# Message phase of a graph network: two half chunks stacked on the partitions, the scan's mask in PSUM, and a spread table search

## The edit

- A chunk's 26 tiles are handled in 4 steps of up to 8 tiles. Alternate tiles go to the two halves of the 128 partitions for `z`, the clamp, exp, log and the maximum; one such instruction covers twice the edges. W2 and W3 become block-diagonal 128 x 128 matrices, and the softplus values and the edge features two separate tiles.
- The mask holds 16 of the 64 channels and lies in PSUM; a chunk's scan is four scans over 16 x 27 elements that use the same mask.
- Gathers take their indices from the resident table of all sources. A gather waits for the 4 tiles that had its place two chunks before, and messages wait for the gathers of their step.
- One block of the table search runs every fourth step, from step 10 on, instead of seven blocks in each of seven pairs of chunks.
- The phase is written out: no engine loops in it.

```diff
-        spef = [sb(f"spef{q}", [P, KP]) for q in range(2)]
+        soft = [sb(f"soft{q}", [P, K // 2 * P]) for q in range(2)]
+        edge = [sb(f"edge{q}", [P, K // 2 * P]) for q in range(2)]
-        mask = [sb(f"mask1_{q}", [P, C, K + 1]) for q in range(2)]
+        mask = [pb(f"mask1_{q}", [P, BANK]) for q in range(2)]
+        quarters = [slice(n * C // 4, (n + 1) * C // 4) for n in range(4)]
...
# GpSimd
-                if not first:
-                    pool.wait_ge(s.msg_ready, i * PAIR_G + (q - 1) * GROUPS)
-                pool.wait_ge(s.idx1_in[q], 16 * (i + 1))
-                for t in range(K):
-                    nc.gpsimd.indirect_dma_start(g[q][:, t, :], None, d.h1_tab,
-                                                 bass.IndirectOffsetOnAxis(idx[q][:, t:t + 1], 0)).then_inc(arrived, 16)
+            for k in range(CHUNKS):
+                for t in range(SIZES[k]):
+                    if k >= 2 and t % GROUP == 0:
+                        pool.wait_ge(s.msg_ready, GROUP_AT[k - 2] + t // GROUP + 1)
+                    edge_at = STARTS[k] + t
+                    nc.gpsimd.indirect_dma_start(g[k % 2][:, t, :], None, d.h1_tab,
+                                                 bass.IndirectOffsetOnAxis(m.sources[:, edge_at:edge_at + 1], 0)).then_inc(s.gather1_in[k % 2][t // (2 * GROUP)], 16)
...
# TensorE
-                nc.tensor.matmul(z[j % 2][:, 0:n], m.w1h[:, :], rbf[q][:, col:col + n], start=True, stop=True)
+                for h in range(2):
+                    col = h * SIZES[k] // 2 * P + zi * GC
+                    last = nc.tensor.matmul(z[n % 2][h * C:(h + 1) * C, 0:count * P], m.w1h[:, :], rbf[k % 2][:, col:col + count * P], ...)
...
-                for t in range(n):
-                    nc.tensor.matmul(out[:, t, :], spef[q][:, col:col + P], m.w23[:, :], ...)
+                    for r in range(tiles // 2):
+                        nc.tensor.matmul(out[:, at:at + P], soft[k % 2][:, col:col + P], m.w2_twice[:, :], ...)
+                        nc.tensor.matmul(out[:, F0 + at:F0 + at + P], edge[k % 2][:, col:col + P], m.w3_twice[:, :], ...)
...
# ScalarE
-                nc.scalar.copy(mask[q][:, :, 1:], over_channels(m.same[:, bass.ds(k * K, K)]))
+                nc.scalar.copy(mask_of(k)[:, :, 1:], over_channels(m.same[:, STARTS[k]:STARTS[k + 1]], C // 4))
...
# VectorE, end of a chunk
-                    nc.vector.tensor_tensor_scan(flat(run[:, :, :]), flat(mask[q][:, :, :]), flat(msg[:, :, :]), 0.0, ALU.mult, ALU.add)
+                    for part in quarters:
+                        nc.vector.tensor_tensor_scan(flat(run_of(k)[:, part, :]), flat(mask_of(k)), flat(msg_of(k)[:, part, :]), 0.0,
+                                                     ALU.mult, ALU.add).then_inc(s.scan1_ready, 1)
...
# VectorE, order of a step
+            for n in range(len(STEPS)):
+                if n + 1 in SEARCH_AT and SEARCH_AT.index(n + 1) % WB == 0:
+                    if n + 1 == SEARCH_AT[0]:
+                        search_table(nc, dve, s, m)
+                    below_nodes(SEARCH_AT.index(n + 1) // WB)
+                clamp(n)
+                if n:
+                    softplus_max(n - 1)
+                if n >= LAG:
+                    message(n - LAG)
+                if n - 1 in SEARCH_AT:
+                    count_edges(SEARCH_AT.index(n - 1))
```

More of the change, by code:

```diff
@@ L35 @@
 GROUP = 4
-GROUPS = -(-K // GROUP)
-PAIR_G = 2 * GROUPS
+ZGROUPS = -(-(K // 2) // GROUP)
+SIZES = [K] * CHUNKS
+STARTS = [sum(SIZES[:k]) for k in range(CHUNKS + 1)]
+STEPS = [(k, z, min(GROUP, SIZES[k] // 2 - z * GROUP)) for k in range(CHUNKS) for z in range(-(-SIZES[k] // (2 * GROUP)))]
+STEP_AT = [[k for k, _, _ in STEPS].index(c) for c in range(CHUNKS)] + [len(STEPS)]
+GROUP_AT = [sum(-(-n // GROUP) for n in SIZES[:k]) for k in range(CHUNKS + 1)]
 ROW = 496
@@ L43 @@
 TURNS = NB // WB
-LAG = 6
+LAG = 3
 SECTIONS = [(0, 12), (12, 24), (24, 36), (36, 44), (44, NB)]
@@ L49 @@
 SKIP = EDGES_PAD + 1
+SEARCH_AT = [10 + 4 * w for w in range(NB)]
 K2 = 31
@@ L57 @@
 assert EDGES <= EDGES_PAD and NODES < NODES_PAD and RP * RC * ROW == EDGES_PAD
-assert 2 <= LAG < GROUPS
+assert 2 <= LAG < ZGROUPS and K % 2 == 0 and GROUP == 4 and GROUP * P == BANK
 assert K2 * CHUNKS2 == T and CHUNKS2 % 2 == 0 and CB * (K2 + 1) == BANK
-assert CHUNKS % 2 == 0 and ROW < BANK and TURNS * WB == NB and 2 * WB <= PAIR_G and TURNS + 1 < CHUNKS // 2 - 1
+assert STARTS[-1] == T and max(SIZES) <= K and not [n for n in SIZES if n % 2]
+assert ROW < BANK and TURNS * WB == NB
 fp32 = mybir.dt.float32
@@ L98, in quads_of, with groups_of, tiles_arrived @@
     return [u for u, (b0, _) in enumerate(QUADS) if section_of(b0, sections) == n]
-def size(j):
-    return min(GROUP, K - j % GROUPS * GROUP)
+def groups_of(n):
+    k, z, count = STEPS[n]
+    at = [t for t in range(2 * z * GROUP, 2 * (z * GROUP + count), GROUP)]
+    return [(GROUP_AT[k] + t // GROUP, t, min(GROUP, SIZES[k] - t)) for t in at]
+def tiles_arrived(n):
+    k, z, _ = STEPS[n]
+    return sum(2 * c for j, y, c in STEPS if y == z and j <= k and j % 2 == k % 2)
 def over_channels(ap, n=C):
@@ L156, in _ @@
             sp.dma_start(m.early.table_i[1:RP, 0, :], table[0:RP - 1, RC - 1, :]).then_inc(s.table_in, 16)
-            sp.wait_ge(s.w23_zero, 1)
-            sp.dma_start(m.w23[C:2 * C, C:2 * C], d.W3).then_inc(s.w3_in, 16)
+            sp.wait_ge(s.w23_zero, 2)
+            for h in range(2):
+                half = slice(h * C, (h + 1) * C)
+                sp.dma_start(m.w2_twice[half, half], d.W2).then_inc(s.w23_in, 16)
+                sp.dma_start(m.w3_twice[half, half], d.W3).then_inc(s.w23_in, 16)
             h1_rows = d.h1_tab.rearrange("(p b) c -> p b c", b=NB)
@@ L181, in _ @@
             act.dma_start(m.sources[:, :], d.src_rows).then_inc(s.sources_in, 16)
-            act.dma_start(m.w2_raw[:, :], d.W2).then_inc(s.w_in, 16)
-            act.dma_start(m.b1_raw[:, :], d.b1.rearrange("(c o) -> c o", o=1)).then_inc(s.w_in, 16)
+            for h in range(2):
+                act.dma_start(m.b1_raw[h * C:(h + 1) * C, :], d.b1.rearrange("(c o) -> c o", o=1)).then_inc(s.w_in, 16)
             act.dma_start(m.b23_f[:, 0:C], d.b2.unsqueeze(0).to_broadcast([3, C])).then_inc(s.w_in, 16)
@@ L266, in prepare @@
                                                     ALU.mult, ALU.add))
-    for j in range(GROUP):
-        ch.step(nc.vector.tensor_copy(m.bias_rows[:, j * 2 * C:(j + 1) * 2 * C], m.b23_s[:, :]))
+    for h in range(2):
+        ch.step(nc.vector.tensor_copy(m.bias_rows[:, h * GROUP * C:(h + 1) * GROUP * C].rearrange("r (j c) -> r j c", c=C),
+                                      m.b23_s[:, h * C:(h + 1) * C].unsqueeze(1).to_broadcast([3, GROUP, C])))
     dve.wait_ge(s.prepare_dve, ch.n)
@@ L305, in sum_phase @@
         GC = GROUP * P
[L306 to L308 removed]
+        rbf = [sb(f"rbf{q}", [P, K * P]) for q in range(2)]
+        soft = [sb(f"soft{q}", [P, K // 2 * P]) for q in range(2)]
+        edge = [sb(f"edge{q}", [P, K // 2 * P]) for q in range(2)]
         rows = sb("rows1", [P, K, C])
         g = [sb(f"h_src{q}", [P, K, C]) for q in range(2)]
[L311 to L314 removed]
+        msg = sb("msg", [P, C * (K + 1)])
+        run = sb("run", [P, C * (K + 1)])
         zeros = sb("zeros", [P, K // 2 * C])
[L316 to L317 removed]
+        zc = [sb(f"zc{q}", [P, GC]) for q in range(2)]
+        lg = [sb(f"lg{q}", [P, GC]) for q in range(2)]
         below = sb("below", [RP, RC, WB * P], bf16)
@@ L321, in sum_phase @@
         found = [pb(f"found{q}", [P, BANK]) for q in range(2)]
[L322 to L326, removed]
+        z = [pb(f"z{q}", [P, GC]) for q in range(2)]
+        hw = [pb(f"hw{q}", [P, BANK]) for q in range(2)]
+        mask = [pb(f"mask1_{q}", [P, BANK]) for q in range(2)]
+        F0 = GROUP * C
+        tail_ps, link_ps = found[0][0:C, 0:P], found[0][0:C, P:2 * P]
+        carry_ps = found[1][:, 0:C]
         tail_t = sb("tail_t", [C, P])
@@ L330, in sum_phase, with by_channel @@
         tail = sb("tail1", [P, C])
+        quarters = [slice(n * C // 4, (n + 1) * C // 4) for n in range(4)]
+        def by_channel(tile, k, channels=C):
+            wide = SIZES[k] + 1
+            return tile[:, 0:channels * wide].rearrange("p (c t) -> p c t", t=wide)
+        msg_of = lambda k: by_channel(msg, k)
+        run_of = lambda k: by_channel(run, k)
+        mask_of = lambda k: by_channel(mask[k % 2], k, C // 4)
         block = ctx.enter_context(nc.Block())
         s1_rows = d.s1.rearrange("(p t) c -> p t c", t=T)
-        v_halves = d.v.rearrange("(p j t) c -> p j (t c)", j=2 * CHUNKS, t=K // 2)
+        v_rows = d.v.rearrange("(p t) c -> p (t c)", t=T)
@@ L350, in load_sources, with load_rbf @@
[L350 to L354, removed]
+            def load_rbf(k):
+                if k >= 2:
+                    sp.wait_ge(s.z_ready, STEP_AT[k - 1])
```

(259 more changed lines are left out.)

82 lines of the change are left out of this document (28 added, 54 removed).

## The computation

```python
h = jnp.maximum(_layernorm(x), 0.0)
# first layer, per edge:
w = softplus_b05(rbf @ W1 + b1) @ W2 + b2      # rbf: [edges, 128], W1: [128, 64]
m = h[src] * w + (edge_f @ W3 + b3)            # edge_f: [edges, 64]
x = x + segment_sum(m, dst)
# second layer: a softmax over the edges of each node, then a projection
```

## The kernel as it stood

| what | value |
|---|---|
| median time | 4523.1 us |
| profiled execution | 4524.53 us, span 4522.7 us |
| GpSimd busy | 3381.3 us (75%) |
| VectorE busy | 2978.2 us (66%) |
| TensorE matmul busy | 2184.5 us (48%) |
| ScalarE busy | 1840.6 us (41%) |
| granted TensorE clock | 0.683 of full speed, mean |

### Profiler output for the unedited kernel

One profiled execution on the slowest core, in us unless ns is written; L12 is line 12 of the kernel. 1 busy time (PEld: TensorE's weight loads), 2 busy tenths in 40 slices (PEclk: granted clock), 3 DMA queues, 4 the chain that ended last, 5 costly groups with the idle time before them and its releaser, 6 DMA issues. The chain is left out here.

```text
span 4522.7 us, 29511 instructions
## 1 busy us (share of the span) xinstructions
PE 2184.5 (48%) x6865; PEld 1054.9 (23%) x6865; DVE 2978.2 (66%) x4291; ACT 1840.6 (41%) x2197; POOL 3381.3 (75%) x3384
## 2 busy tenths in 40 slices
PE   3777765655565555555552333333333333333335
PEld 1333332222232222222341111111111111111115
DVE  5666655555555555555545777777777777777777
ACT  2333333333333333334223444444444444444442
POOL 5777777777777777777677777777777777777764
PEclk7878877777777777777655666666666666666666
DMA  5445454444445445454213444444444444444432
GB/s 183 138 138 149 141 154 145 142 148 145 147 144 143 147 145 152 138 146 149 78 53 118 156 155 151 160 162 161 162 161 161 162 154 160 156 157 153 153 138 98
DMA packets 183683, 655.98 MB, mean 145 GB/s; under 512 B 71073, under 2 KB 71453, under 8 KB 158256
## 3 DMA queue, kind: packets, MB, share of 16 engines
q1 hardware_dynamic: 74801, 487.97, 31.1%
q0 software_dynamic: 108048, 166.21, 14.6%
q10 hardware_dynamic: 750, 0.93, 0.1%
HBM read 381.01 MB, written 273.87 MB: 145 GB/s over the span
## 5 line engine op out<-in xcount | busy, mean ns | idle before, releaser
L396 POOL DMA_INDIRECT h_src<-h_tab,idx x1612 | 1703.9, 1057 | 519.4 <-issue 484.3
L948 POOL DMA_INDIRECT ah_src<-tab,sources x1612 | 1523.3, 945 | 491.2 <-issue 491.2
L1171 PE MATMUL zb_ps<-ah_src,ident 128*128 128x496 f32 x416 | 403.7, 1061 | 1078.0 <-DMA ah_src<-tab,sources 1078.0
L431 PE MATMUL hw<-w,spef 128*128 128x128 f32 x3224 | 564.8, 327 | 555.5 <-DVE msg L607 554.8
L431 PEld LDWEIGHTS hw<-w,spef 128*128 128x128 f32 x3224 | 480.2, 227 | 979.8 <-issue 655.6
L483 ACT ACTIVATE lg<-zc 64x512 f32<-64x512 f32 x434 | 260.0, 599 | 1101.9 <-DVE zc L581 1091.8
L417 PE MATMUL z<-rbf,w1h 128*64 128x512 f32 x868 | 543.3, 714 | 323.1 <-DVE spef L590 248.4
L604 DVE TENSOR_TENSOR msg<-h_src,hw 128x256 f32<-128x256 f32 x434 | 236.0, 544 | 602.3 <-DMA h_src<-h_tab,idx 598.1
L1078 DVE TENSOR_TENSOR_SCAN mx<-mask,zb_ps 128x512 f32<-128x512 f32 x208 | 253.6, 1219 | 468.1 <-PE zb_ps L1171 452.6
L978 ACT ACTIVATE wt<-wt 128x496 f32<-128x496 f32 x208 | 128.8, 619 | 1015.2 <-DVE wt L1081 1015.1
L581 DVE TENSOR_SCALAR zc<-z,b1h 64x512 f32<-64x512 f32 x434 | 305.6, 704 | 297.7 <-PE z L417 289.8
(11 more groups left out here) (221 smaller groups left out, 3099.0 us busy)
## 6 DMA issues: line engine op xcount, KB each, us to landing
rbf<-in_rbf_t SPq DMA_DIRECT2D x62, 1664.0 KB
s<-rows SPq DMA_DIRECT2D x52, 1984.0 KB, 7.0
maxima<-mx SPq DMA_DIRECT2D x52, 1024.0 KB, 4.3
spef<-in_ef_t SPq DMA_DIRECT2D x62, 832.0 KB, 6.9
v<-zeros SPq DMA_DIRECT2D x62, 832.0 KB
s<-rows SPq DMA_DIRECT2D x62, 832.0 KB, 3.5
vin<-v SPq DMA_DIRECT2D x52, 992.0 KB, 5.0
h_src<-h_tab,idx POOLq DMA_INDIRECT x1612, 2.4
```

Source lines behind the costliest of these rows:

```text
L396: nc.gpsimd.indirect_dma_start(g[q][:, t, :], None, d.h1_tab, bass.IndirectOffsetOnAxis(idx[q][:, t:t + 1], 0)).then_inc(arrived, 16)
L431: nc.tensor.matmul(out[:, t, :], spef[q][:, col:col + P], m.w23[:, :], start=(t == 0), stop=False, skip_group_check=True)
L948: nc.gpsimd.indirect_dma_start(g[k % G2][:, t, :], None, d.tab2, bass.IndirectOffsetOnAxis(m.sources[:, k * K2 + t:k * K2 + t + 1], 0)).th ...
L1171: nc.tensor.matmul(out[:, :, 1:], m.ident[:, :], g[k % G2][:, :, c].rearrange("p t c -> p c t"), start=False, stop=True, skip_group_check= ...
```

## Timing with the edit

The edit saved 3.9% of the run time.

The changed kernel takes 4349.25 us (median, 4347.92 to 4349.54) against 4523.24 us: a ratio of 0.9614, 95% interval 0.9603 to 0.9626, or 174 us less. The profiled execution's span went from 4522.7 to 4346.1 us.

The account below looks back on a forecast made before the run. The prediction took GpSimd's 1612 one-column gathers to bound the kernel where the change acts. From 4523.24 us it took 170 us for gathers held by scans and 5 us for indices and buffer release: 4348 us, range 4332 to 4382.

Parts of the forecast that it names:

- GpSimd bounds the phase, and the other engines have room: Message phase: GpSimd's 1612 gathers set the time; in 600 us it was busy 465, TensorE 337, VectorE 329, ScalarE 224.
- The scan locks GpSimd out of SBUF, and a mask in PSUM ends that: Message phase: one gather per chunk takes about 4.3 us beside VectorE's 3.76 us all-SBUF scan; others take 0.94 us.
- The four scans are only a cost off the path: VectorE's scans in the message phase: an estimated 4 x 1.02 us a chunk instead of 3.76, off the path.
- The outcome named as the strongest adverse one: Message scans: PSUM mask still holds gathers, nothing saved, four scans add about 0.3 us a chunk; some 4545 us; chance slower 0.03.
- 165 to 170 us go with the scans, and 11 to 15 us of the search's preparation stay: Message gathers: of 181 us excess, about 2.7 us a chunk over 62 chunks goes; the search's table preparation, 11 to 15, stays.
- The held gather of about 4.3 us: Message phase: one gather per chunk takes about 4.3 us, ending just after VectorE's 3.76 us scan.
- Resident indices and finer waits save perhaps 5 us: Message phase: direct use of the resident indices and finer buffer release save perhaps 5 us more.
- Stacking and the spread search are worth almost nothing: Message phase: stacking nearly halves VectorE's and ScalarE's passes, but these wait for gathers; the spread search fits TensorE's idle time.

## Afterwards

### Why the prediction was right, and where its steps were not

The main cause, shown: message gathers on GpSimd set the time of the phase, and VectorE's masked scan, with both inputs in SBUF, held one of them up in each of 62 chunks. Of the 181 us by which the gathers exceeded 945 ns each, 176 us lay in the 62 gathers beside a scan. Without that hold their busy time fell from 1703.9 to 1528.9 us, 175.0 us, and the kernel from 4523.24 to 4349.25 us, 174.0 us. The kernel before with only the scan changed (four scans, mask in PSUM) took 4354 us, and its gathers 1528.6 us.

- *GpSimd bounds the phase, and the other engines have room.* Right. In a steady 600 us the work of VectorE fell from 329 to 299 us and that of ScalarE from 224 to 150 while TensorE's rose from 337 to 426 (62 us of it the search's, which now falls into that stretch); the gathers that set the time go on at 0.94 us plus 0.30 of issue.
- *The scan locks GpSimd out of SBUF, and a mask in PSUM ends that.* Right, but not the only way to end it. With the changed kernel's mask back in SBUF and its four scans kept, the time was 4417 us: the memory is worth 66 us there. The Trainium skill, "SBUF — State Buffer", section "Who interferes with whom", says that a VectorE instruction with two SBUF inputs contends with a GpSimd instruction that reads SBUF, and one with at most one SBUF input does not, outside VectorE's two-port modes. For the scans the traces agree: about 1.6 us for a gather held by one of the four scans with two SBUF inputs, 0.94 us beside scans with one.
- *The four scans are only a cost off the path.* This step failed. Their length was near the estimate (3.90 us together, and 4 x 1.02 estimated), but cutting is itself a gain: the kernel before with four SBUF scans ran at 0.9776 of its time, and its gathers lost 99.3 us; only the other 76.0 of the 175 came with the move to PSUM. A scan holds back a gather that begins beside it until it ends, so one of 3.76 us makes a gather last 3.8 us on average; between four scans of 1.04 us gathers get through at about 1.6 us. The outcome named as the strongest adverse one, 4545 us if a PSUM mask still held the gathers back, was wrong for that reason: with its mask back in SBUF the changed kernel took 4417 us. The forecast time does not rest on this step.
- *165 to 170 us go with the scans, and 11 to 15 us of the search's preparation stay.* Slightly off. The mean loss was (1703.9 - 1528.9) / 62 = 2.8 us a chunk and not the 2.7 of the one stretch it was read from, so 175 us went; at 945 ns a gather, 5.6 us stay. The held gather of about 4.3 us that the prediction names for every chunk is one of the longer ones: 61 of the 62 took 3.3 to 4.5 us.
- *Resident indices and finer waits save perhaps 5 us.* Not in the gathers. The last message gather starts at 2048.58 us in the changed kernel and at 2048.96 us in the one with only the scan changed. The waits on messages in the old profile (6.7 us in all) were 22 times the 0.30 us that every gather's issue takes, so nothing was to be had there. The 5 us by which the two kernels' medians differ show at the end of the phase, where GpSimd stands 14.8 us before the node phase's first gather instead of 19.3. The kernel before stood there for 14.6 us, so in these profiles the change to the scan alone made that wait longer, and the rest of the change took it back. The intervals of the two ratios overlap, so this part is not settled.
- *Stacking and the spread search are worth almost nothing.* Right: with neither, the gathers took 1528.6 us.

The predicted 4348 us is the time before less 170 and 5 us. The first of these fell 5 us short of the measured 175, and the second was not found as a gain over the kernel before. That the two nearly cancel, and the forecast lies within 2 us of 4349.25, is luck; that it lies in its range is not.

### What to carry to other kernels

Where GpSimd issues the gathers that set the pace, look at the longest of them on the timeline and at what VectorE does just then; a mean of 1057 ns against a floor of 945 was one instruction in 26 taking four times as long. Cut the VectorE instruction beside it into shorter ones, or give it one input from PSUM. Here cutting helped by itself and needed no PSUM, and a PSUM input took away what was left; a PSUM input without cutting was not tried on this scan. Fewer passes on engines that wait for the gathers bought no time here.

### What the runs showed of the hardware that was not expected

Four back-to-back scans with both inputs in SBUF, 3.90 us together (each record overlaps the next by about 0.08 us), delayed the gathers by 1.1 us a chunk ((1596.2 - 1528.9) / 62), where one scan of 3.76 us delayed them by 2.8: a waiting gather gets in at the boundary between two VectorE instructions. The ends of the long gathers show it. In the kernel before, 61 gathers that began during a scan took over 1.0 us, and each ended 0.75 to 0.76 us after that scan's end. With the changed kernel's mask back in SBUF there were 109, and each ended 0.75 to 0.77 us after the end of the short scan in which it began, although the next scan had usually started by then. In the kernel before, the 36 gathers that had begun ahead of a scan and ran into it took 0.94 to 1.01 us. VectorE's scans hardly became longer (1039 ns each, 1036 with the mask in PSUM).

The hold is not the scan's alone, and it does not need two SBUF inputs. In the changed kernel the table search shows it too (timeline):

```profile
94.28 2.22 DVE L306 TENSOR_TENSOR table<-table_i 104x1984 f32<-104x1984 int32 x1
94.89 2.43 POOL L406 DMA_INDIRECT h_src<-h_tab,sources  x1 [0.30 <-issue]
...
97.57 1.20 DVE L313 CAST table_hi<-table 104x1988 bf16<-104x1988 f32 x1
97.62 1.95 POOL L406 DMA_INDIRECT h_src<-h_tab,sources  x1 [0.30 <-issue]
...
102.17 1.94 DVE L537 TENSOR_SCALAR below<-turn_node,table_first 104x896 bf16<-104x896 f32 x3
102.68 0.99 POOL L406 DMA_INDIRECT h_src<-h_tab,sources  x1 [0.30 <-issue]
...
780.43 0.69 DVE L537 TENSOR_SCALAR below<-turn_node,table_first 104x896 bf16<-104x896 f32 x1
780.62 1.30 POOL L406 DMA_INDIRECT h_src<-h_tab,sources  x1 [0.30 <-issue]
```

A subtraction of two SBUF tiles stretched a gather to 2.43 us and a cast with one SBUF input another to 1.95 us. The comparisons, of one SBUF tile with a column of scalars, hold gathers too, but they are short: the gather at 102.68 began 0.17 us before the end of the first of three and lost almost nothing, while the one at 780.62, with 0.49 us of its comparison left, took 1.30 us. In all four cases the gather ended 0.8 us after the instruction in which it had begun. Why a cast and a comparison of one SBUF tile hold a gather back, and a scan with one SBUF input does not, no run here settles.
